# Fetching 42 of 1568 gather columns per pass row by row on SyncE and ScalarE

## Chip, cores and metric

One core of a Trainium2 chip runs one program. The metric is the device time of one execution in microseconds, of which the profile shows one execution in full. Times of kernels are medians of several executions.

## What is computed

A graph network over 12500 nodes of 64 features, 200000 edges sorted by destination, in four layers. Each layer normalises the node features (`h`), passes messages along the edges and adds the result to `x`. Three layers read one row of `h` per edge and sum (or take the maximum) over the edges of a node:

```python
# layer 1: per destination node the mean, max, min and std of h[src]
m = h[src]
s = segment_sum(m, dst); s2 = segment_sum(m * m, dst)
mx = segment_max(m, dst); mn = segment_min(m, dst)
# layer 2: per source node the sum of h[dst]
out = segment_sum(x[src], dst)        # called with the two ends exchanged
# layer 3: per destination node the sum over edges of relu(h[src] + We edge_attr + be)
messages = relu(x[row] + edge_attr @ We.T + be)
aggregated = segment_sum(messages, col)
```

## The kernel before

The edges, padded to 200704, lie as 128 lanes (partitions) of `TILES` = 1568 columns: column t holds edge t of every lane. A pass over the edges walks the columns in order, in 392 groups of `GRP` = 4 columns. The node features of the layer stand in a table in HBM, `htab`, one row of 256 bytes per node. Three passes work in this way: `pna_edges` (the maximum pass, line 1285), `sum_edges` (the sum pass, 1587) and `gine_edges` (the attribute pass, 1680). Between them lie node stages, which the change leaves alone.

In each pass the engines work on a group in turn, bound by semaphores, with four gather buffers (`PAR` = 4) and two store buffers:

- VectorE copies the four index columns of a group into a small tile (`sources`, lines 1327, 1616, 1739), four groups ahead.
- GpSimd issues one indirect DMA per column (`gather`, lines 1307, 1607, 1707): 128 rows of `htab` into `G[:, g, k, :]`, one per partition, by the index in `win`. It waits for the copy and for the buffer.
- In the maximum pass ScalarE squares and negates the gathered group (lines 1316, 1318). In the attribute pass SyncE loads 64 KB of edge attributes (1776), TensorE embeds them with `We` (1721), VectorE adds gather and embedding (1748) and ScalarE takes the relu (1731).
- VectorE runs along the columns (`runs`): each step is the step before times a gate plus the gathered row (1340 and 1344 on 128 features each, 1628 and 1760 on 64).
- SyncE stores the group's four running rows to HBM (1360, 1642, 1786).

`pipeline` (line 74) writes each engine's loop: the first 16 columns as static code, a hardware loop of 96 turns over 16 columns with addresses worked out in registers, and the last 16 as static code. `carry_over` (1222) then joins the lanes' ends. Elsewhere, line 562 loads three single rows of 4.5 KB into one partition each, and line 513 (`swap`) is issued on SyncE and ScalarE at the same time in the sorting stage.

Of the kernel before, what the change touches and what calls it, by code (L numbers as in the profile page):

```python
# [23 lines left out]
BF16 = mybir.dt.bfloat16  # L24
FP16 = mybir.dt.float16
I32 = mybir.dt.int32
ALU = mybir.AluOpType
# [10 lines left out]
BODY = 16  # L38
GRP = 4
PAR = BODY // GRP  # L40
ITERS = TILES // BODY
# [27 lines left out]
def at(i, g):  # L69

    return i + g // PAR, g % PAR


def pipeline(eng, *stages):

    depth = len(stages) - 1

    def body(i, first=False, last=False):  # L80
        if first:
            for g in range(depth):
                for j in range(g + 1):
                    stages[j](*at(0, g - j))
        for g in range(PAR):
            for j, stage in enumerate(stages):
                if not (last and g + depth - j >= PAR):
                    stage(*at(i, g + depth - j))

    body(0, first=True)  # L90
    with eng.Fori(1, ITERS - 1) as i:
        body(i)
    body(ITERS - 1, last=True)

# [10 lines left out]
def build(nc, x3, srcL, dstL, dstprev, typeL, attrT, w0, w1, b1r, gam, bet,  # L105
          weT, g1T, g1b, g2T, g2b, out):
    ctx = ExitStack()
    with ctx:
# [12 lines left out]
        def sems(name, n):  # L121
# [20 lines left out]
            {"row": sb(f"row_{o}", [P, TILES + BODY], I32), "gate": sb(f"gate_{o}", [P, TILES], BF16),  # L142
# [49 lines left out]
        pool_passed, pe_passed, sp_passed = sem("pool_passed"), sem("pe_passed"), sem("sp_passed")  # L192
# [4 lines left out]
        with ExitStack() as st:  # L197
# [15 lines left out]
            with nc.Block() as block:  # L213
# [51 lines left out]
                def _(dve):  # L265
# [17 lines left out]
                    for o in (by_dst, by_src):  # L283
                        step(dve.memset(o["row"][:, TILES:TILES + BODY], 0))
# [999 lines left out]

        def pna_edges():

            win_ready, gathered = sem("pe_win_ready"), sems("pe_gathered", PAR)
            parts_done, sum_done, max_done = sem("pe_parts"), sem("pe_sum"), sem("pe_max")
            sent = sems("pe_sent", 2)
            with ExitStack() as st:  # L1290
                def tmp(name, shape, dt=FP32):
                    return st.enter_context(nc.sbuf_tensor(unique(name), shape, dt))
                win = tmp("win", [P, PAR, GRP], I32)
                G = tmp("G", [P, PAR, GRP, 3 * F])
                Wo = tmp("Wo", [P, 2, GRP, 4 * F])
                out_v = r1.rearrange("(p t) f -> p t f", p=P)

                with nc.Block() as block:  # L1298
                    @block.gpsimd
                    def _(pool):  # L1300
                        def gather(i, g):
                            n = i * PAR + g
                            pool.wait_ge(win_ready, n + 1)
                            wait(pool, max_done, (n - PAR) * GRP + GRP)
                            pool.sem_inc(pool_passed, 1)
                            for k in range(GRP):
                                pool.indirect_dma_start(  # L1307
                                    G[:, g, k, F:2 * F], None, htab[0],
                                    bass.IndirectOffsetOnAxis(win[:, g, k:k + 1], 0)).then_inc(gathered[g], 16)
                        pipeline(pool, gather)  # L1310

                    @block.scalar
                    def _(act):
                        def parts(i, g):
                            act.wait_ge(gathered[g], i * (GRP * 16) + GRP * 16)
                            act.activation(G[:, g, :, 2 * F:3 * F], G[:, g, :, F:2 * F], ACT.Square  # L1316
                                           ).then_inc(parts_done, 1)
                            act.activation(G[:, g, :, 0:F], G[:, g, :, F:2 * F], ACT.Copy, scale=-1.0  # L1318
                                           ).then_inc(parts_done, 1)
                        pipeline(act, parts)  # L1320

                    @block.vector
                    def _(dve):

                        dve.memset(Wo[:, 1, GRP - 1, :], 0.0).then_inc(sum_done, 1)

                        def sources(n, g):
                            dve.tensor_copy(win[:, g, :], by_dst["row"][:, bass.ds(n * GRP, GRP)]  # L1328
                                            ).then_inc(win_ready, 1)

                        def runs(i, g):
                            n, b = i * PAR + g, g % 2
                            dve.wait_ge(parts_done, n * 2 + 2)
                            wait(dve, sent[b], (i * 2 + g // 2) * 16)
                            sources(n + PAR, g)
                            for k in range(GRP):
                                before = Wo[:, b, k - 1, :] if k else Wo[:, 1 - b, GRP - 1, :]
                                t = bass.ds(n * GRP + k, 1)
                                dve.wait_ge(sum_done, n * GRP + k + 1)
                                dve.scalar_tensor_tensor(Wo[:, b, k, 0:2 * F], before[:, 0:2 * F],  # L1340
                                                         by_dst["gate"][:, t], G[:, g, k, F:3 * F], ALU.mult, ALU.add
                                                         ).then_inc(sum_done, 1)
                                wait(dve, max_done, n * GRP + k)
                                dve.scalar_tensor_tensor(Wo[:, b, k, 2 * F:4 * F], before[:, 2 * F:4 * F],  # L1344
                                                         gate_max[:, t], G[:, g, k, 0:2 * F], ALU.add, ALU.max
                                                         ).then_inc(max_done, 1)

                        for g in range(PAR):
                            sources(g, g)
                        pipeline(dve, runs)  # L1350
# [236 lines left out]
        def sum_edges():  # L1587

            win_ready, gathered, sum_done, sent = (
                sem("se_win"), sems("se_gathered", PAR), sem("se_sum"), sems("se_sent", 2))  # L1590
            with ExitStack() as st:
                def tmp(name, shape, dt=FP32):
                    return st.enter_context(nc.sbuf_tensor(unique(name), shape, dt))
                win = tmp("win", [P, PAR, GRP], I32)
                G = tmp("G", [P, PAR, GRP, F])
                Wo = tmp("Wo", [P, 2, GRP, F])
                out_v = r2.rearrange("(p t) f -> p t f", p=P)
                with nc.Block() as block:
                    @block.gpsimd
                    def _(pool):  # L1600
                        def gather(i, g):
                            n = i * PAR + g
                            pool.wait_ge(win_ready, n + 1)
                            wait(pool, sum_done, (n - PAR) * GRP + GRP + 1)
                            pool.sem_inc(pool_passed, 1)
                            for k in range(GRP):
                                pool.indirect_dma_start(  # L1607
                                    G[:, g, k, :], None, htab[1], bass.IndirectOffsetOnAxis(win[:, g, k:k + 1], 0)).then_inc(gathered[g], 16)
                        pipeline(pool, gather)

                    @block.vector
                    def _(dve):

                        dve.memset(Wo[:, 1, GRP - 1, :], 0.0).then_inc(sum_done, 1)

                        def sources(n, g):
                            dve.tensor_copy(win[:, g, :], by_src["row"][:, bass.ds(n * GRP, GRP)]  # L1617
                                            ).then_inc(win_ready, 1)

                        def runs(i, g):  # L1620
                            n, b = i * PAR + g, g % 2
                            dve.wait_ge(gathered[g], i * (GRP * 16) + GRP * 16)
                            wait(dve, sent[b], (i * 2 + g // 2) * 16)
# [347 lines left out]
```

## Time and profile before

| | |
|---|---|
| median of 3 executions | 7696.96 us (7688.39 to 7697.41) |
| the profiled execution | 7693.33 us |
| its span, first to last instruction | 7691.6 us |
| GpSimd busy | 5267.0 us (68% of the span) |
| VectorE busy | 3269.7 us (43%) |
| TensorE busy | 1254.8 us (16%) |
| ScalarE busy | 796.2 us (10%) |
| DMA | 547.51 MB, 71 GB/s over the span |

Busy shares are means over stages with different limits, so the three passes are read one by one. A gather counts as busy on GpSimd while GpSimd writes its descriptors; its data lands later. Idle time is the time of an engine just before an instruction, with what ended it; "issue" means that nothing in the profile held it. SPq and ACTq are the instruction queues of SyncE and ScalarE, whose issues of DMAs are not counted as busy.

### The profile page before, as it was taken

How to read it: one execution, taken by the hardware profiler on the slowest of the kernel's cores; microseconds unless marked ns; L12 is line 12 of the kernel's file. 1: busy time of each engine (PE TensorE's matmuls, PEld its weight loads, DVE VectorE, ACT ScalarE, POOL GpSimd, SP SyncE). 2: the span in 40 equal slices, each digit the busy share in tenths (PEclk: the TensorE clock that was granted, in tenths of full speed). 3: DMA queues.
4: the chain of work that ended last, by engine and by line, in shares of the span. 5: the costliest groups of instructions: out<-in, count | busy, mean ns of one | idle time of the engine just before them, and what ended most of it. 6: DMA issues, size and time to landing. Idle time of an engine off the chain costs nothing. (4 is left out here: it accounts for less than half of the span.)

```text
span 7691.6 us, 63710 instructions
## 1 busy us (share of the span) xinstructions
PE 1254.8 (16%) x5607; PEld 1008.7 (13%) x5607; DVE 3269.7 (43%) x9536; ACT 796.2 (10%) x2386; POOL 5267.0 (68%) x5618
## 2 busy tenths in 40 slices
PE   0000830000000000510000000000033333333336
PEld 0000410000000000410000000000033333333333
DVE  9986864444444444652222222222233333333332
ACT  0001841111111111210000000000000000000001
POOL 5106657777777777627777777776577777777776
PEclk6555965555555555755555555555555555555555
DMA  1002013333333333212222222221122222222221
GB/s 47 6 21 60 0 65 127 128 128 129 126 129 127 129 127 129 79 35 52 52 52 53 52 52 52 52 53 48 41 65 65 65 66 65 65 65 66 65 65 44
DMA packets 366334, 547.51 MB, mean 71 GB/s; under 512 B 116158, under 2 KB 216638, under 8 KB 364673
## 3 DMA queue, kind: packets, MB, share of 16 engines
q1 hardware_dynamic: 198018, 361.11, 12.5%
q0 software_dynamic: 168000, 184.57, 12.3%
q10 hardware_dynamic: 288, 1.57, 0.1%
q14 instruction: 23, 0.18, 0.0%
q8 instruction: 5, 0.08, 0.0%
HBM read 217.13 MB, written 326.54 MB: 71 GB/s over the span
## 5 line engine op out<-in xcount | busy, mean ns | idle before, releaser
L1607 POOL DMA_INDIRECT G<-htab,win x1568 | 1494.5, 953 | 601.7 <-issue 476.0
L1307 POOL DMA_INDIRECT G<-htab,win x1568 | 1530.8, 976 | 523.3 <-issue 342.6
L1707 POOL DMA_INDIRECT G<-htab,win x1568 | 1493.3, 952 | 478.4 <-issue 416.3
L1721 PE MATMUL bank<-We,attr 33*128 33x64 f32 x3136 | 764.3, 422 | 1381.2 <-DMA attr<-attrT 1379.8
L1721 PEld LDWEIGHTS bank<-We,attr 33*128 33x128 f32 x3136 | 696.9, 324 | 1448.7 <-issue 820.8
L1241 PE MATMUL bank<-ident,Wo 128*128 128x128 f32 (+1 forms) x4 | 1.5, 414 | 4110.0 <-PEq L1298 2059.2
L1748 DVE TENSOR_TENSOR D<-G,bank 128x256 f32<-128x256 f32 x392 | 165.2, 421 | 1190.9 <-DMA G<-htab,win 1186.3
L1617 DVE COPY win<-row_src 128x4 int32 (+1 forms) x396 | 68.0, 172 | 1275.9 <-DMA G<-htab,win 1275.9
L1340 DVE SCALAR_TENSOR_TENSOR Wo<-Wo,gate_dst,G 128x128 f32<-128x128 f32 x1568 | 545.5, 348 | 19.2
L1344 DVE SCALAR_TENSOR_TENSOR Wo<-Wo,gate_max,G 128x128 f32<-128x128 f32 x1568 | 540.3, 345 | 0.1
L1241 PEld LDWEIGHTS bank<-ident,Wo 128*128 128x128 f32 (+1 forms) x4 | 0.6, 167 | 4110.6 <-issue 4110.6
L1628 DVE SCALAR_TENSOR_TENSOR Wo<-Wo,gate_src,G 128x64 f32<-128x64 f32 x1568 | 450.4, 287 | 182.2
L1328 DVE COPY win<-row_dst 128x4 int32 (+1 forms) x396 | 67.7, 172 | 1067.9 <-ACT G L1318 1067.9
L1760 DVE SCALAR_TENSOR_TENSOR Wo<-Wo,gate_dst,D 128x64 f32<-128x64 f32 x1568 | 448.9, 286 | 158.3 <-DVE Wo L1760 9.8
L581 POOL DMA_INDIRECT HY<-src_blocks,src_blk_i x98 | 116.5, 1189 | 386.6 <-DMA src_blocks<-HY 357.1
L970 POOL DMA_INDIRECT R<-r,win x294 | 295.3, 1004 | 120.0 <-issue 80.1
L1731 ACT ACTIVATE D<-D 128x256 f32<-128x256 f32 x392 | 163.3, 417 | 1824.9 <-DVE D L1748 1824.9
L1316 ACT ACTIVATE G<-G 128x256 f32<-128x256 f32 x392 | 163.1, 416 | 1743.0 <-DMA G<-htab,win 1743.0
L1254 ACT ACTIVATE lasts<-bank 64x128 f32<-64x128 f32 (+1 forms) x3 | 0.9, 308 | 2012.3 <-PE bank L1243 2012.3
L1139 ACT ACTIVATE prod<-bank,C 128x64 f32<-128x64 f32 x882 | 193.2, 320 | 51.0 <-PE bank L1119 50.7
L404 DVE TENSOR_TENSOR Z<-Z 128x1024 f32<-128x1024 f32 x156 | 191.1, 1225 | 5.3
L1119 PE MATMUL bank<-w,hT 128*128 128x384 bf16 x882 | 192.3, 327 | 0.0
(304 smaller groups left out, 2599.5 us busy)
## 6 DMA issues: line engine op xcount, KB each, us to landing
r<-Wo SPq DMA_DIRECT2D x392, 512.0 KB, 2.8
r<-Wo SPq DMA_DIRECT2D x784, 128.0 KB, 1.8
G<-htab,win POOLq DMA_INDIRECT x4704, 2.5
attr<-attrT SPq DMA_DIRECT2D x392, 64.0 KB, 1.9
htab<-HY SPq DMA_DIRECT2D x6, 1568.0 KB, 5.2
R<-r,win POOLq DMA_INDIRECT x294, 2.4
X<-x SPq DMA_DIRECT2D x1, 3136.0 KB, 10.8
out<-X SPq DMA_DIRECT2D x1, 3136.0 KB, 8.9
```

The costliest lines, as they stand in the source:

```text
L404: step(dve.tensor_tensor(outs[0], ins[0], ins[1], ALU.min))
L970: pool.indirect_dma_start(R[:, q, k, :], None, table, bass.IndirectOffsetOnAxis(win[:, q, k:k + 1], 0)).then_inc(fetched[q], 16)
L1119: mm = pe.matmul(bank[3 * k + c][:, 0:384], left, right[:, cols], start=q == 0, stop=q == 3)
L1139: act.activation(prod[:, b, k, r, :], bank[3 * k + c][:, o:o + F], ACT.Copy, scale=C[:, bass.ds(m, 1), r:r + 1].rearrange("p a r -> p (a r ...
L1307: pool.indirect_dma_start(G[:, g, k, F:2 * F], None, htab[0], bass.IndirectOffsetOnAxis(win[:, g, k:k + 1], 0)).then_inc(gathered[g], 16)
L1340: dve.scalar_tensor_tensor(Wo[:, b, k, 0:2 * F], before[:, 0:2 * F], by_dst["gate"][:, t], G[:, g, k, F:3 * F], ALU.mult, ALU.add).then_in ...
L1344: dve.scalar_tensor_tensor(Wo[:, b, k, 2 * F:4 * F], before[:, 2 * F:4 * F], gate_max[:, t], G[:, g, k, 0:2 * F], ALU.add, ALU.max).then_i ...
L1607: pool.indirect_dma_start(G[:, g, k, :], None, htab[1], bass.IndirectOffsetOnAxis(win[:, g, k:k + 1], 0)).then_inc(gathered[g], 16)
L1628: dve.scalar_tensor_tensor(Wo[:, b, k, :], before, by_src["gate"][:, bass.ds(n * GRP + k, 1)], G[:, g, k, :], ALU.mult, ALU.add).then_inc( ...
L1707: pool.indirect_dma_start(G[:, g, k, :], None, htab[2], bass.IndirectOffsetOnAxis(win[:, g, k:k + 1], 0)).then_inc(gathered[g], 16)
L1721: mm = pe.matmul(bank[b][:, k * F:k * F + F], attr[:, b, k * P:k * P + P], We[:, :], start=True, stop=True)
L1760: dve.scalar_tensor_tensor(Wo[:, b, k, :], before, by_dst["gate"][:, bass.ds(n * GRP + k, 1)], D[:, b, k, :], ALU.mult, ALU.add).then_inc( ...
```

## The change

Of every 28 groups, groups 8, 18 and 27 have three gathers instead of four. The rows of the fourth column are fetched by direct DMAs of one row each, 52 to 60 lanes by SyncE and 68 to 76 by ScalarE, into a tile `GR` of three columns. The ids of these columns are copied, transposed on TensorE, turned to integers by ScalarE, written to HBM and read back into one partition for each engine, at the start of each pass. Each engine then reads ids into registers and issues its rows a few per group, for the special column after the next one (and, at the start, for the first one as well). GpSimd's gathers are straight code over all 392 groups, read their indices from the full index tile, and have seven buffers. There are four store buffers, and the loops of the other engines go over 28 groups per turn.

The diff, cut to its core (the sum pass follows the same pattern; its ScalarE does nothing but fetch rows, in registers of 32):

```diff
-BODY = 16
 GRP = 4
-PAR = BODY // GRP
-ITERS = TILES // BODY
+GROUPS = TILES // GRP
+RING = 7
+SENT = 4
+PASSES = {"max": {"unroll": 28, "at": (8, 18, 27), "by_sp": 60},
+          "sum": {"unroll": 28, "at": (8, 18, 27), "by_sp": 56},
+          "attr": {"unroll": 28, "at": (8, 18, 27), "by_sp": 52}}
...
+    def columns(self, g):
+        return GRP - (g in self.at)
...
+    def share(self, i, g, lanes):
+        j = next(k for k, last in enumerate(self.at) if last >= g)
+        first = self.at[j - 1] + 1 if j else 0
+        length = self.at[j] - first + 1
+        k, quads = g - first, lanes // 4
+        todo = []
+        if isinstance(i, int) and i == 0 and j == 0 and k < length - 3:
+            todo.append((0, 0, 4 * (k * quads // (length - 3)), 4 * ((k + 1) * quads // (length - 3))))
+        if not (isinstance(i, int) and i * self.m + j + 1 == self.n):
+            todo.append((i * self.m + j + 1, (j + 1) % self.m,
+                         4 * (k * quads // length), 4 * ((k + 1) * quads // length)))
+        return todo
...
+        def list_columns(dve, apart, side_f):
+            for j, g in enumerate(apart.at):
+                dve.tensor_copy(side_f[:, j::apart.m],
+                                apart.order["row"][:, g * GRP + GRP - 1:TILES:apart.unroll * GRP]).then_inc(side_f_in, 1)
+        def turn_list(pe, apart, side_f, turn, copies):
+            pe.wait_ge(side_f_in, copies + apart.m)
+            pe.transpose(bank[7][0:apart.n, 0:P], side_f[:, :], ident[:, :]).then_inc(side_turned, 1)
+        def list_ids(act, apart, side_i, turn):
+            act.wait_ge(side_turned, turn + 1)
+            act.activation(side_i[:, :], bank[7][0:apart.n, 0:P], ACT.Copy).then_inc(side_i_in, 1)
+        def keep_list(sp, apart, side_i, ids, turn):
+            kept = side_list[turn * 56:turn * 56 + apart.n, :]
+            sp.wait_ge(side_i_in, turn + 1)
+            sp.dma_start(kept, side_i[:, :]).then_inc(side_out, 16)
+            sp.wait_ge(side_out, turn * 16 + 16)
+            for q, (lo, hi) in enumerate(((0, apart.by_sp), (apart.by_sp, P))):
+                sp.dma_start(ids[q:q + 1, 0:apart.n * (hi - lo)].rearrange("o (n w) -> o n w", w=hi - lo),
+                             kept[:, lo:hi].unsqueeze(0)).then_inc(side_in, 16)
+        def fetch_rows(eng, regs, table, ids, q, apart, i, g, GR, cols, landed):
+            lanes, lane_0 = (apart.by_sp, 0) if q == 0 else (apart.by_act, apart.by_sp)
+            for number, j, lo, hi in apart.share(i, g, lanes):
+                if hi > lo:
+                    eng.load(regs[0:hi - lo], ids[q:q + 1, bass.ds(number * lanes + lo, hi - lo)])
+                    for e in range(lo, hi):
+                        node = eng.snap(regs[e - lo], min_val=0, max_val=NPAD - 1)
+                        eng.dma_start(GR[lane_0 + e:lane_0 + e + 1, j, cols], table[bass.ds(node, 1), :]
+                                      ).then_inc(landed[j], 16)
 def pna_edges():
...
-                        def gather(i, g):
-                            n = i * PAR + g
-                            pool.wait_ge(win_ready, n + 1)
-                            wait(pool, max_done, (n - PAR) * GRP + GRP)
-                            pool.sem_inc(pool_passed, 1)
-                            for k in range(GRP):
+                        for n in range(GROUPS):
+                            g, r = n % U, n % RING
+                            wait(pool, max_done, (n - RING) * GRP + GRP)
+                            for k in range(apart.columns(g)):
+                                t = n * GRP + k
                                 pool.indirect_dma_start(
-                                    G[:, g, k, F:2 * F], None, htab[0],
-                                    bass.IndirectOffsetOnAxis(win[:, g, k:k + 1], 0)).then_inc(gathered[g], 16)
-                        pipeline(pool, gather)
+                                    G[:, r, k, own], None, htab[0],
+                                    bass.IndirectOffsetOnAxis(by_dst["row"][:, t:t + 1], 0)).then_inc(gathered[r], 16)
...
                         def parts(i, g):
+                            n, r, j = i * U + g, g % RING, apart.which(g)
+                            act.wait_ge(gathered[r], base[r] + apart.landed(i, g))
+                            square_and_negate(G[:, r, 0:apart.columns(g), :], last=j is None)
+                            if j is not None:
+                                act.wait_ge(rows_sp[j], i * (apart.by_sp * 16) + apart.by_sp * 16)
+                                act.wait_ge(rows_act[j], i * (apart.by_act * 16) + apart.by_act * 16)
+                                square_and_negate(GR[:, j, :], last=True)
+                            if isinstance(i, int) and i == 0 and g == 0:
+                                act.wait_ge(side_in, turn * 32 + 32)
+                            wait(act, max_done, apart.free(i, g) * GRP)
+                            act.sem_inc(act_passed, 1)
+                            fetch_rows(act, regs, htab[0], ids, 1, apart, i, g, GR, own, rows_act)
+                        pipeline(act, U, parts)
...
                         def runs(i, g):
-                            n, b = i * PAR + g, g % 2
+                            n, b, r, j = i * U + g, g % SENT, g % RING, apart.which(g)
                             dve.wait_ge(parts_done, n * 2 + 2)
-                            wait(dve, sent[b], (i * 2 + g // 2) * 16)
-                            sources(n + PAR, g)
+                            wait(dve, sent[b], (i * (U // SENT) + g // SENT) * 16)
                             for k in range(GRP):
-                                before = Wo[:, b, k - 1, :] if k else Wo[:, 1 - b, GRP - 1, :]
+                                before_it = Wo[:, b, k - 1, :] if k else Wo[:, (b - 1) % SENT, GRP - 1, :]
+                                row = G[:, r, k, :] if k < apart.columns(g) else GR[:, j, :]
                                 t = bass.ds(n * GRP + k, 1)
                                 dve.wait_ge(sum_done, n * GRP + k + 1)
...
+                        keep_list(sp, apart, side_i, ids, turn)
+                        sp.wait_ge(side_in, turn * 32 + 32)
+                        regs = [sp.alloc_register(f"max_sp{j}") for j in range(16)]
                         def store(i, g):
-                            n, b = i * PAR + g, g % 2
+                            n, b = i * U + g, g % SENT
                             sp.wait_ge(sum_done, n * GRP + GRP + 1)
                             sp.sem_inc(sp_passed, 1)
                             sp.wait_ge(max_done, n * GRP + GRP)
                             sp.sem_inc(sp_passed, 1)
                             sp.dma_start(out_v[:, bass.ds(n * GRP, GRP), :], Wo[:, b, :, :]).then_inc(sent[b], 16)
-                        pipeline(sp, store)
-                        for b in range(2):
-                            sp.wait_ge(sent[b], ITERS * PAR // 2 * 16)
-                carry_over(r1, 4 * F, Wo[:, 1, GRP - 1, :], by_dst, with_max=True)
+                            fetch_rows(sp, regs, htab[0], ids, 0, apart, i, g, GR, own, rows_sp)
+                        pipeline(sp, U, store)
...
 def gine_edges():
...
                         def message(i, g):
-                            n, b = i * PAR + g, g % 2
+                            n, b = i * U + g, g % 2
                             act.wait_ge(x_done, n + 1)
                             act.activation(D[:, b, :, :], D[:, b, :, :], ACT.Relu).then_inc(d_done, 1)
-                        pipeline(act, message)
+                            if isinstance(i, int) and i == 0 and g == 0:
+                                act.wait_ge(side_in, turn * 32 + 32)
+                            wait(act, x_done, apart.free(i, g))
+                            act.sem_inc(act_passed, 1)
+                            fetch_rows(act, regs, htab[2], ids, 1, apart, i, g, GR, own, rows_act)
+                        pipeline(act, U, message)
...
```

## Rows read from the trace of the kernel before

**Rows 1.** Busy time by stage; the maximum, sum and attribute pass.

```profile
core 0: us, PE busy (x) PEld busy (x) DVE busy (x) ACT busy (x) POOL busy (x), PEclk, DMA share, GB/s
1075.00:3084.00 2009.00, 0.00 (x0) 0.00 (x0) 924.87 (x3519) 282.17 (x782) 1530.76 (x1568) 0.50 0.39 127
3390.00:5362.00 1972.00, 0.00 (x0) 0.00 (x0) 516.15 (x1955) 0.00 (x0) 1494.44 (x1568) 0.50 0.21 52
5550.00:7522.00 1972.00, 764.34 (x3136) 696.86 (x3136) 624.30 (x2342) 162.86 (x391) 1493.30 (x1568) 0.50 0.26 65
```

**Rows 2.** The gather lines: count, shortest, median, longest in ns, first and last start.

```profile
L1307 POOL DMA_INDIRECT G<-htab,win x1568: 951/955/1270, 1075.6 to 3082.7; - x196
...
L1607 POOL DMA_INDIRECT G<-htab,win x1568: 947/952/1014, 3390.1 to 5361.1; - x196
...
L1707 POOL DMA_INDIRECT G<-htab,win x1568: 947/952/1013, 5550.4 to 7520.3; - x196
```

**Rows 3.** Timeline, GpSimd in the maximum and sum pass: start, duration, instruction, idle.

```profile
2000.12 1.05 POOL L1307 DMA_INDIRECT G<-htab,win  x1 [0.30 <-DVE win L1328]
...
2002.78 0.95 POOL L1307 DMA_INDIRECT G<-htab,win  x1 [0.30 <-issue]
...
4001.23 0.95 POOL L1607 DMA_INDIRECT G<-htab,win  x1 [0.30 <-issue]
```

**Rows 4.** Waits in total (us, times, longest); then a group by line.

```profile
ACT G L1316 <- DMA G<-htab,win: 1743.0, 392, 20.7
...
SPq L1641 <- DVE Wo L1628: 1701.7, 392, 8.8
...
L1740 DVE COPY win<-row_dst 128x4 int32 (+1 forms) x396 | 99.6, 257 | 0.0
```

**Rows 5.** Issues of one row each, line 562, SyncE: durations, then the timeline.

```profile
L562 SPq DMA_DIRECT2D Z<-w x3: 252/253/429, 694.9 to 695.6; - x3
...
694.88 1.02 SPq L562 DMA_DIRECT2D Z<-w  x3
```

**Rows 6.** A store on SyncE with its register instructions, and a lone load.

```profile
L1786 SPq DMA_DIRECT2D r<-Wo x392: 332/369/375, 5563.5 to 7525.9; - x196
L1786 SPq FUSED_REGOPS  x384: 37/43/47, 5584.1 to 7509.9; - x192
L1786 SPq MOVE r<-Wo x384: 29/29/37, 5584.2 to 7510.0; - x192
...
L1415 SPq DMA_DIRECT2D bias<-b1r x1: 425/425/425, 3102.0 to 3102.0; - x1
```

**Rows 7.** Timeline, SyncE: a store and the load behind it, dynamic, then static.

```profile
6308.27 0.37 SPq L1786 DMA_DIRECT2D r<-Wo  x1
6308.84 0.32 SPq L1776 DMA_DIRECT2D attr<-attrT  x1
...
7514.54 0.37 SPq L1786 DMA_DIRECT2D r<-Wo  x1
7514.96 0.42 SPq L1776 DMA_DIRECT2D attr<-attrT  x1
```

**Rows 8.** Timeline of the attribute pass, one group.

```profile
6310.88 1.94 PE L1721 MATMUL bank<-We,attr 33*128 33x64 f32 x8 [2.82 <-DMA attr<-attrT]
...
6311.10 0.42 DVE L1748 TENSOR_TENSOR D<-G,bank 128x256 f32<-128x256 f32 x1 [3.07 <-DMA G<-htab,win]
...
6311.51 0.32 DVE L1760 SCALAR_TENSOR_TENSOR Wo<-Wo,gate_dst,D 128x64 f32<-128x64 f32 x1
...
6311.99 1.12 DVE L1760 SCALAR_TENSOR_TENSOR Wo<-Wo,gate_dst,D 128x64 f32<-128x64 f32 x3 [0.16 <-DVE Wo L1760]
```

**Rows 9.** Issues of DMAs: count, KB each, median us from issue to landing.

```profile
attr<-attrT SPq DMA_DIRECT2D x392, 64.0 KB, 1.9
```

**Rows 10.** Line 513, issued on SyncE and ScalarE at once.

```profile
L513 SPq DMA_DIRECT2D Z<-Z x6: 508/583/621, 420.4 to 484.7; - x6
L513 ACTq DMA_DIRECT2D Z<-Z x6: 518/904/1208, 420.4 to 484.7; - x6
```

More of the change, by code:

```diff
@@ L1312, in _ @@
+                    @block.tensor
+                    def _(pe):
+                        turn_list(pe, apart, side_f, turn, copies)
                     @block.scalar
                     def _(act):
[L1314 to L1319 removed]
@@ L1320, in _, with square_and_negate @@
-                        pipeline(act, parts)
+                        list_ids(act, apart, side_i, turn)
+                        regs = [act.alloc_register(f"max_act{j}") for j in range(16)]
+                        def square_and_negate(a, last):
+                            square = act.activation(a[..., 2 * F:3 * F], a[..., own], ACT.Square)
+                            negate = act.activation(a[..., 0:F], a[..., own], ACT.Copy, scale=-1.0)
+                            if last:
+                                square.then_inc(parts_done, 1)
+                                negate.then_inc(parts_done, 1)
@@ L1587, in sum_edges @@
         def sum_edges():
-            win_ready, gathered, sum_done, sent = (
-                sem("se_win"), sems("se_gathered", PAR), sem("se_sum"), sems("se_sent", 2))
+            apart = edge_sum
+            turn, base, copies, _ = before["sum"]
+            U = apart.unroll
+            sum_done, sent = sem("se_sum"), sems("se_sent", SENT)
+            own = slice(0, F)
             with ExitStack() as st:
@@ L1609, in _ @@
-                        pipeline(pool, gather)
+                        for n in range(GROUPS):
+                            g, r = n % U, n % RING
+                            wait(pool, sum_done, (n - RING) * GRP + GRP + 1)
+                            for k in range(apart.columns(g)):
+                                t = n * GRP + k
+                                pool.indirect_dma_start(
+                                    G[:, r, k, :], None, htab[1],
+                                    bass.IndirectOffsetOnAxis(by_src["row"][:, t:t + 1], 0)).then_inc(gathered[r], 16)
@@ new lines, in _, with rows @@
+                    @block.tensor
+                    def _(pe):
+                        turn_list(pe, apart, side_f, turn, copies)
+                    @block.scalar
+                    def _(act):
+                        list_ids(act, apart, side_i, turn)
+                        regs = [act.alloc_register(f"sum_act{j}") for j in range(32)]
+                        act.wait_ge(side_in, turn * 32 + 32)
+                        def rows(i, g):
+                            wait(act, sum_done, apart.free(i, g) * GRP + 1)
+                            act.sem_inc(act_passed, 1)
+                            fetch_rows(act, regs, htab[1], ids, 1, apart, i, g, GR, own, rows_act_2)
+                        pipeline(act, U, rows)
@@ L1766, in _ @@
-                        pipeline(dve, add, runs)
+                        pipeline(dve, U, add, runs)
                     @block.sync
@@ L1786, in store @@
                             sp.dma_start(out_v[:, bass.ds(n * GRP, GRP), :], Wo[:, b, :, :]).then_inc(sent[b], 16)
-                        pipeline(sp, load, nothing, store)
-                        for b in range(2):
-                            sp.wait_ge(sent[b], ITERS * PAR // 2 * 16)
-                carry_over(r3, F, Wo[:, 1, GRP - 1, :], by_dst)
+                            if isinstance(i, int) and i == 0 and g == 0:
+                                sp.wait_ge(side_in, turn * 32 + 32)
+                            fetch_rows(sp, regs, htab[2], ids, 0, apart, i, g, GR, own, rows_sp)
+                        pipeline(sp, U, load, nothing, store)
+                        for b in range(SENT):
+                            sp.wait_ge(sent[b], GROUPS // SENT * 16)
+                carry_over(r3, F, Wo[:, SENT - 1, GRP - 1, :], by_dst)
         def gine_nodes():
```

230 lines of the change are left out of this document (135 added, 95 removed).

## Prediction

> **What bounds the kernel now.** I read the windows of the three edge passes first [rows 1]. They take 2009, 1972 and 1972 us, together 5953 of the span's 7691.6. GpSimd is busy for 1531, 1494 and 1493 us of them with 1568 gathers each; VectorE is busy for at most 925 us, ScalarE for 282. TensorE's granted clock is 0.50 (1.2 GHz) in all three, and no edit gives TensorE enough to do to change that.
>
> Then the gather lines [rows 2]. The median gather takes 0.952 us (0.955 in the maximum pass). From the first and last start the pitch is (3082.7 - 1075.6)/1567 = 1.281 us in the maximum pass, 1.258 in the sum pass and 1.257 in the attribute pass. The single gathers [rows 3] show the reason: 0.95 us, 0.30 us idle, and again, whether "issue" or VectorE's copy of the indices stands behind the idle time. So GpSimd never waits for anybody for long; the count of its gathers times this pitch is the pass. Who waits is the rest [rows 4]: ScalarE 1743 us for the gathers of the maximum pass, SyncE 1702 us for the sums of the sum pass.
>
> **What is removed: 42 gathers per pass.** Each comes at the pitch of its pass: 42 x 1.281 = 53.8 us, 42 x 1.258 = 52.8, 42 x 1.257 = 52.8, in all **159.4 us**. GpSimd then needs per 28 groups (109 gathers instead of 112) 139.6, 137.1 and 137.0 us, where it took 143.5, 140.9 and 140.8.
>
> **Written-out gathers, direct index columns, ring of seven, four store buffers.** These aim at waits that are not there. In sum and attribute pass the pitch is the 0.952 + 0.30 of a gather that waits for nothing, loop register work included, so they give 0; the copy `sources` leaves VectorE (0.26 us each in the attribute pass [rows 4]), which is idle half the time or more: 0. The maximum pass has 0.024 us more per gather (37 us in all). Its VectorE operations are 128 x 128 wide, and the gathers beside them are the long ones (1.05 us beside 0.95 [rows 3]). These operations stay, so I keep the 37 us; if they came from the index copies, up to 37 us more would go, and this sets the lower end. The first gather of a pass no longer waits for the copy: 1 us per pass, 3 in all.
>
> **What is added: rows on SyncE and ScalarE.** This decides the case, for 42 x 128 = 5376 rows per pass must be issued inside the time of GpSimd. Cost of one row, from the nearest rows:
> - the issue: line 562 issues three DMAs of one row each; the second and third take 0.252 and 0.253 us, and three take 1.02 us, so 0.043 us lies between two [rows 5]. A 128-partition store takes 0.33 to 0.37 [rows 6], the upper end.
> - the address in a register: between a store and the attribute load behind it lie 8.84 - 8.27 - 0.37 = 0.20 us where the address is dynamic and 0.05 where it is not [rows 7]; the 0.20 hold one fused register instruction and one move [rows 6]. A row has the same two. So 0.25 + 0.20 = 0.453 us.
> - the id read from SBUF into a register: the trace has no such instruction. Below: a move, 0.03. Above: as much as the whole register work in front of an issue, 0.20. The code reads 4 to 20 ids with one instruction, so I take 0.067, near the register instructions.
>
> That makes **0.52 us per row**, with 0.48 to 0.65 as bounds. Per 28 groups:
> - ScalarE: 204, 216 and 228 rows: 106, 112 and 119 us. Its own work, by estimate from the register rows (activations run beside the sequencer, only their waits and issue count): 0.5, 0.2 and 0.35 us per group, 14, 6 and 10 us. Sum **120, 118 and 128 us**, against GpSimd's 139.6, 137.1 and 137.0.
> - SyncE: 180, 168 and 156 rows: 94, 87 and 81 us. A store is 0.37 + 0.20 + a wait of about 0.08 = 0.65 (0.75 with the second wait of the maximum pass), the attribute load 0.55 more: 21, 18 and 34 us. Sum **115, 106 and 115 us**.
>
> Both fit beside GpSimd. The nearest is ScalarE in the attribute pass, where 0.558 us per row fills the time; in the sum pass it is 0.61, in the maximum pass 0.62.
>
> **Waits that this adds.** Behind SyncE's rows stand its own stores, and in the attribute pass the next load. There a loop closes over two groups: load to landing 1.9 us, embedding 1.94, add 0.42, four run steps 1.6, then store 0.65 and 5.6 rows 2.9 [rows 8, 9]: 9.4 us, 4.7 per group, against GpSimd's 137.0/28 = 4.89. It fits with 4%. Behind ScalarE's rows stand the parts (maximum) and the relu (attribute), for which VectorE waits; the ring of seven lets GpSimd run some 34 us ahead, so a burst costs nothing and only the average counts.
>
> **The start of a pass.** The first special column is due at group 8, and its rows come in the first six groups together with two thirds of the next column's. In the attribute pass ScalarE has 76 + 51 rows there, 66 us, after some 10 us for the list's way through TensorE, ScalarE, HBM and back. GpSimd meets its ring at group 13 to 15, 64 to 74 us in. I put 9 us of stall there, 4 in the maximum pass (68 + 45 rows) and none in the sum pass, where ScalarE waits for nobody: 13 us, with 0 and 30 as ends.
>
> **Sum.** 7693.3 (the profiled execution; the median of the three runs is 7697.0, 0.05% above) - 159.4 - 3 + 13 = 7544. I say **7545 us**, 2% less.
>
> **Rivals.**
> 1. *The attribute pass becomes ScalarE's or SyncE's.* At 0.58 us per row ScalarE needs 132 + 10 = 142 us there, 1.2 more than before per 28 groups, and SyncE's loop comes to 4.8 per group; the other two passes keep their gain: 7693 - 53.8 - 52.8 + 14 x 1.2 + 13 = **7617**. For it: the margins of 4 and 7% are smaller than the doubt in the row's cost. Against it: the issue and its register work are both measured.
> 2. *Slower: the row costs over 0.61 us.* Before, the three passes took 425.2 us per 28 groups; ScalarE needs 648 rows x c + 29, which is the same at c = 0.611. From there every pass goes at ScalarE's pace. One way: SyncE and ScalarE issue at once and hinder each other. Line 513 does so, with 0.51 us at the least on both queues, against 0.33 to 0.43 for lone issues [rows 5, 6, 10]. A factor of 1.4 on 0.253 gives c = 0.62 and 14 x (431 - 425) + 13 = 97 us more, 7790. The other way: each id read costs the 0.20 us of the register work, c = 0.65: ScalarE 147, 146 and 158 us, 14 x 25.4 = 356 us more and 13 for the starts, **8062**. Against the first: line 513 moves 256 KB per issue, whose descriptors fill the queues, and a row is 256 bytes. Against the second: several ids come with one instruction.
>    The Trainium skill speaks for the second: "Runtime: NRT & Kernel Launch", Instruction fetch mechanics, says that a register load is about 200 ns per register even in bulk. By that rule a row is an estimated 0.653 us and the sum is the 8062 of this rival. No row here shows a register load, so it keeps its chance.
> 3. *The gathers get longer.* 0.024 us more per gather is what wide VectorE work does to them in the maximum pass. If the many small writes into SBUF do the same in all passes, 3 x 1526 x 0.024 = 110 us come back: **7655**.
> 4. *It does not do what it says*, for example since the straight code of 1526 gathers is fetched late and eats the gain: **7693**. Against it: 0.95 us per instruction leaves much time to fetch.
>
> **Chances.** Forecast 0.53, first rival 0.18, second 0.20, third 0.06, fourth 0.03. A measurement of this kernel can tell about 0.2%, 15 us. Faster by more: 0.53 + 0.18 + most of the third = 0.76. Within 0.2%: 0.05. Slower: 0.19. The range for 8 in 10 takes in the forecast, the first and third rivals, and the lower end of a maximum pass that also loses its 37 us: **7510 to 7700**.
>
> **What would show it.** Right: three gather lines with 1526 gathers each, a pitch of 1.28, 1.26 and 1.26, idle time still "issue"; passes of about 1957, 1920 and 1928 us; issues of rows of 0.25 us on both queues at a spacing of about 0.5; the wait for the attribute load and for ring places only in the first 80 us of a pass. Wrong: GpSimd waiting for VectorE through a whole pass (second rival in all three, first rival in the attribute pass alone), VectorE or ScalarE waiting for `GR<-htab`; row issues of 0.35 us and more, or a register load of 0.2 us per id; gathers of a median above 0.97 (third). What would break the prediction is a row above 0.56 us.

## The result, and the profile after

| | before | after |
|---|---|---|
| median of four runs, us | 7696.60 (7688.39 to 7697.41) | 7737.56 (7729.85 to 7741.65) |
| profiled execution, span | 7691.6 | 7732.1 |
| ratio to before | 1 | 1.0060 [1.0047, 1.0072] |

The forecast was 7545 us with 7510 to 7700 as its range. The kernel became slower by 0.6%, outside the range and on the other side.

First the windows of the three edge passes of the kernel after, with the columns of [rows 1], and its three gather lines, with those of [rows 2]:

```profile
1074.00:3038.00 1964.00, 0.41 (x1) 0.11 (x1) 862.31 (x3132) 290.95 (x865) 1480.42 (x1526) 0.50 0.41 132
3337.00:5257.00 1920.00, 0.40 (x1) 0.11 (x1) 446.10 (x1568) 0.27 (x1) 1452.81 (x1526) 0.50 0.22 55
5440.00:7551.00 2111.00, 754.07 (x3097) 687.98 (x3097) 575.18 (x1976) 161.37 (x388) 1453.46 (x1527) 0.50 0.25 62
```
```profile
L1422 POOL DMA_INDIRECT G<-htab,row_dst x1526: 949/955/1797, 1074.6 to 3035.6; - x191
...
L1743 POOL DMA_INDIRECT G<-htab,row_src x1526: 947/952/1010, 3337.6 to 5254.9; - x191
...
L1863 POOL DMA_INDIRECT G<-htab,row_dst x1526: 946/952/1012, 5440.7 to 7548.2; - x191
```

The first two passes did what was forecast, from first to last gather:

| pass | before | forecast | after | after - before |
|---|---|---|---|---|
| maximum | 2007.1 | 1957 | 1961.0 | -46.1 |
| sum | 1971.0 | 1920 | 1917.3 | -53.7 |
| attribute | 1969.9 | 1928 | 2107.5 | +137.6 |

The stretches between and around the passes give another -9.9 and +12.6 us (the latter behind the last gather, 171.3 before and 183.9 after). The sum is 40.5 us, the difference of the spans. The 12.6 us belong to the attribute pass as well: in the first experiment below this last stretch is 168.5. So all of the loss lies in the attribute pass, and there GpSimd's busy time fell with the count of gathers, as in the other two. It waits.

The waits of the kernel after (engine, tile and line waited at, what it waited for: us in total, times, longest):

```profile
ACT D L1891 <- DVE D L1911: 1520.8, 306, 8.5
PE bank L1878 <- DMA attr<-attrT: 1361.3, 389, 10.6
DVE D L1911 <- PE bank L1878: 1319.8, 377, 8.8
...
POOL G L1863 <- issue: 425.3, 1367, 2.7
...
POOL G L1863 <- DVE D L1911: 222.2, 148, 5.6
```
and of SyncE's queue, with the same wait in the kernel before below it:
```profile
SPq L1949 <- DVE Wo L1925: 328.6, 213, 4.2
```
```profile
SPq L1785 <- DVE Wo L1760: 1432.9, 390, 9.1
```

Read them as a ring. GpSimd waits for VectorE's add to free a place (148 times, 222 us). Before, the add waited for the gather [rows 8]; now it waits for the embedding of TensorE (377 of 392 groups). TensorE waits for the attribute load, and the load is issued by SyncE. Nobody in this ring is full: SyncE still waits 328.6 us for sums, ScalarE 1520.8 for adds. A ring in which everybody waits is a latency loop, and one stretch of the timeline shows it (start, duration, queue or engine, line, instruction, times; in brackets the idle time before it):

```profile
6491.45 0.33 SPq L1940 DMA_DIRECT2D attr<-attrT  x1
...
6493.34 1.97 PE L1878 MATMUL bank<-We,attr 33*128 33x64 f32 x8 [2.13 <-DMA attr<-attrT]
6493.59 0.39 SPq L1950 DMA_DIRECT2D r<-Wo  x1
...
6494.93 1.55 SPq L1395 DMA_DIRECT2D GR<-htab  x4
6495.55 0.42 DVE L1911 TENSOR_TENSOR D<-G,bank 128x256 f32<-128x256 f32 x1 [2.23 <-PE bank L1878]
6495.89 1.54 DVE L1925 SCALAR_TENSOR_TENSOR Wo<-Wo,gate_dst,D 128x64 f32<-128x64 f32 x4
...
6496.68 0.32 SPq L1940 DMA_DIRECT2D attr<-attrT  x1
...
6497.68 0.38 SPq L1950 DMA_DIRECT2D r<-Wo  x1
...
6499.23 3.22 SPq L1395 DMA_DIRECT2D GR<-htab  x8
...
6502.66 0.32 SPq L1940 DMA_DIRECT2D attr<-attrT  x1
```

The load at 6491.45 feeds the matmuls at 6493.34, and these the add at 6495.55. In VectorE's program the runs of the group before stand behind this add, and they feed the store at 6497.68. Behind the store stand eight rows, and only then, at 6502.66, comes the load of the group after next, 11.2 us after the first. The loop closes over two groups because SyncE's program has the load only two groups ahead of the store; the number of attribute buffers, two as well, does not set it, as the first experiment shows. The load at 6496.68 belongs to the other group under way; the other loop runs through the same queue.

Term by term, from the starts in the timeline, as means over groups 40 to 369 of the attribute pass, in us:

| | forecast | after | before |
|---|---|---|---|
| load to first matmul | 1.9 | 1.98 | 2.00 |
| embedding | 1.94 | 1.95 | 1.95 |
| end of embedding to first run step (wait and add) | 0.42 | 0.58 | 3.58 |
| runs | 1.6 | 1.55 | 1.55 |
| sum ready to store issued | in 0.65 | 0.82 | 0.24 |
| store | 0.65 | 0.38 | 0.37 |
| rows with their id reads, to the load after next | 2.9 | 3.60 | 0.37 |
| sum, two groups | 9.4 | 10.86 | 10.06 |
| per group | 4.7 | **5.43** | 5.03 |

Before, 3.58 us stood in the third line because the pass was not this loop's: it went at GpSimd's pace of 5.03 per group, and the slack collected at the add. After, GpSimd alone would need 137.0/28 = 4.89 per group; the loop needs 5.43.

### The profile page after: what moved, and what is told of

The parts are those of the page before. It is cut to its first block and busy times, and to the rows that moved or that the text cites. A ratio compares the mean times of both kernels' runs of the same rounds, so it can differ in the third digit from the quotient of the medians.

```text
span 7732.1 us, 107700 instructions
## 1 busy us (share of the span) xinstructions
PE 1251.5 (16%) x5610; PEld 1005.7 (13%) x5610; DVE 3092.2 (40%) x8397; ACT 806.1 (10%) x2474; POOL 5132.7 (66%) x5492
## 5 line engine op out<-in xcount | busy, mean ns | idle before, releaser
L1863 POOL DMA_INDIRECT G<-htab,row_dst x1526 | 1452.9, 952 | 655.7 <-issue 425.3
L1743 POOL DMA_INDIRECT G<-htab,row_src x1526 | 1452.8, 952 | 589.2 <-issue 465.1
L1422 POOL DMA_INDIRECT G<-htab,row_dst x1526 | 1480.4, 970 | 526.7 <-issue 422.0
L1780 DVE SCALAR_TENSOR_TENSOR Wo<-Wo,gate_src,G 128x64 f32<-128x64 f32 x1526 | 434.9, 285 | 1469.3 <-DMA G<-htab,row_src 1293.6
L1472 DVE SCALAR_TENSOR_TENSOR Wo<-Wo,gate_dst,G 128x128 f32<-128x128 f32 x1526 | 529.1, 347 | 1100.2 <-DMA r<-Wo 780.3
L1891 ACT ACTIVATE D<-D 128x256 f32<-128x256 f32 x392 | 163.2, 416 | 1961.9 <-DVE D L1911 1520.8
L1436 ACT ACTIVATE G<-G 128x256 f32<-128x256 f32 x392 | 160.9, 410 | 1663.7 <-DMA G<-htab,row_dst 1238.8
L459 DVE TENSOR_TENSOR Z<-Z 128x1024 f32<-128x1024 f32 x156 | 191.1, 1225 | 5.3
L460 DVE TENSOR_TENSOR Z<-Z 128x1024 f32<-128x1024 f32 x156 | 189.9, 1218 | 0.0
L1437 ACT ACTIVATE G<-G 128x256 f32<-128x256 f32 x392 | 154.3, 394 | 0.0
```

The costliest lines, as they stand in the source:

```text
L459: step(dve.tensor_tensor(outs[0], ins[0], ins[1], ALU.min))
L1422: pool.indirect_dma_start(G[:, r, k, own], None, htab[0], bass.IndirectOffsetOnAxis(by_dst["row"][:, t:t + 1], 0)).then_inc(gathered[r], 16)
L1472: dve.scalar_tensor_tensor(Wo[:, b, k, 0:2 * F], before_it[:, 0:2 * F], by_dst["gate"][:, t], row[:, F:3 * F], ALU.mult, ALU.add).then_inc ...
L1743: pool.indirect_dma_start(G[:, r, k, :], None, htab[1], bass.IndirectOffsetOnAxis(by_src["row"][:, t:t + 1], 0)).then_inc(gathered[r], 16)
L1780: dve.scalar_tensor_tensor(Wo[:, b, k, :], before_it, by_src["gate"][:, bass.ds(n * GRP + k, 1)], row, ALU.mult, ALU.add).then_inc(sum_don ...
L1863: pool.indirect_dma_start(G[:, r, k, :], None, htab[2], bass.IndirectOffsetOnAxis(by_dst["row"][:, t:t + 1], 0)).then_inc(gathered[r], 16)
```

## Experiments

Theory A: the attribute pass is the loop through SyncE's queue. Theory B: ScalarE, with its 228 rows per 28 groups, delays the relu. Theory C: the row fetches disturb transfers or engines. "Before" in each ratio is the kernel before on the same chip. Three chips were used, on which it took 7683.82, 7704.98 and 7680.97 us, so runs are compared by their ratios and not by their microseconds.

**The load one group earlier.** The stages of SyncE are set apart by one more empty stage. The same loads, stores and rows remain, but the load of a group is issued ahead of the rows of one more group, and the loop through the store closes over three groups instead of two. The attribute buffers stay at two.

```diff
-                        pipeline(sp, U, load, nothing, store)
+                        pipeline(sp, U, load, nothing, nothing, store)
```

> Theory A, the loop through SyncE: the attribute load stands behind the rows on SyncE, and only two loads are ever ahead, so the time of the rows is part of a loop of load, landing, embedding, add, runs, store, rows, load over two groups. With the load issued one group earlier (the same two attribute buffers) the rows leave that loop. The attribute pass then goes at GpSimd's pace: 14 x 137.0 plus a start of some 10 us, about 1930 us against 2107, and the kernel takes 7737 - 178 = about 7560 us. Theory B, ScalarE's rows hold up the relu: nothing on ScalarE changes, so 7737. Theory C, all instructions of the pass are slower (contention): 7737.

Measured: 7532.86 us, 0.9812 [0.9795, 0.9828] of before. The gather line and the wait lines of this kernel:

```profile
L1863 POOL DMA_INDIRECT G<-htab,row_dst x1526: 947/952/1012, 5446.1 to 7364.3; - x191
its engine sat idle before it (us, times) until:
  issue: 463.0, 1518
```
```profile
DVE D L1911 <- DMA G<-htab,row_dst: 872.2, 292, 3.9
...
DVE D L1911 <- PE bank L1878: 190.9, 75, 8.9
```

The pass takes 1918.2 us, 1.258 per gather: the price of [rows 2] to the last digit. GpSimd's idle time is "issue" again, and the add waits for gathers 292 times and for TensorE 75 times, where it was 377. In the loop's terms the load after next now goes out 1.25 us ahead of the store instead of 3.60 behind it, and 3.16 us of slack are back at the add. One empty stage is worth 1.0060 - 0.9812 = 2.5%, 191 us. With ScalarE's rows and all fetches unchanged, B and C fall.

The same kernel once more:

> The kernel of e1_load_ahead beside the next on one chip: 0.981 of the kernel before.

Measured: 7533.36 us, 0.9813 [0.9799, 0.9826].

**No rows in the attribute pass alone.** A flag takes the special columns out of one pass: all 1568 columns are gathered, no ids are read, no rows fetched.

```diff
-          "attr": {"unroll": 28, "at": (8, 18, 27), "by_sp": 52}}
+          "attr": {"off": True, "unroll": 28, "at": (8, 18, 27), "by_sp": 52}}
```

> In the attribute pass alone GpSimd gathers all 1568 columns again and nobody fetches rows there; ring, store buffers and written-out code stay. Theories A and B: the whole loss came with the rows of this pass, which now takes 1568 x 1.257 = 1971 us, the time of before; the other two passes keep their 106 us; the kernel takes 7737 - 137 = about 7600 us. If the loss came from the other parts of the change in this pass (long loops, ring, written-out gathers), the pass stays above 2050 us and the kernel near 7700.

Measured: 7581.83 us, 0.9870 [0.9854, 0.9887]. The pass runs from 5440.4 to 7409.3, 1968.9 us, as before; the other two keep their gain. So the loss came with the rows of this one pass and the code that fetches them, and not with its ring, its store buffers or its written-out gathers.

**No rows anywhere.** The same flag in all three passes leaves the ring of seven, four store buffers, written-out gathers and the missing index copies.

> No rows in any pass: GpSimd gathers all 1568 columns three times. What is left of the change is the ring of seven, four store buffers, the written-out gathers and the missing index copies. The prediction put all of them at 0, apart from 3 us at the starts: 7690 to 7697 us. If the 0.024 us more per gather of the maximum pass came from VectorE's index copies, its pitch falls from 1.281 to 1.257 us and the kernel to 7657.

Measured: 7680.02 us, 0.9996 [0.9986, 1.0006]. The gather line of its maximum pass (its lines stand three further down):

```profile
L1425 POOL DMA_INDIRECT G<-htab,row_dst x1568: 951/955/1112, 1074.7 to 3078.2; - x196
```

Its pitch is 2003.5/1567 = 1.279 us, against 1.281 before. Together, without rows, these four parts are worth nothing, as forecast, and the 0.024 us more per gather in the maximum pass don't come from the index copies: these are gone and it is still there.

**More and fewer rows on SyncE.** If the loop sets the pass, its time follows SyncE's share, whatever ScalarE has.

```diff
-          "attr": {"unroll": 28, "at": (8, 18, 27), "by_sp": 52}}
+          "attr": {"unroll": 28, "at": (8, 18, 27), "by_sp": 64}}
```

> In the attribute pass 64 lanes of a special column by SyncE and 64 by ScalarE, instead of 52 and 76. SyncE gets 36 rows more per 28 groups, 1.3 per group, ScalarE as many fewer. Theory A: 1.3 x 0.42 = 0.54 us more in each turn of the loop over two groups, 0.27 per group, 392 groups: 106 us more, about 7840. Theory B: ScalarE is relieved of 36 x 0.38 = 14 us per 28 groups, so the pass falls to GpSimd's pace and the kernel to 7560 to 7600. Theory C: no difference, 7737.

Measured: 7883.23 us, 1.0261 [1.0244, 1.0278]; the pass takes 2245.6 us, 138 more. The sign is that of Theory A; the size is above the 106 expected, which took 0.42 us for a row.

```profile
DVE D L1911 <- PE bank L1878: 1531.6, 388, 9.8
```

The other way, with by_sp 40:

> In the attribute pass 40 lanes by SyncE, 88 by ScalarE. Theory A, the loop through SyncE: 64 lanes cost 0.38 us per group more than 52, so 40 should give 0.38 back, 5.43 - 0.38 = 5.05 us per group, still above GpSimd's 4.89; the pass comes to about 1980 us and the kernel to about 130 to 145 us less than the changed kernel on the same chip. Theory B, ScalarE: it gets 36 rows more, 14 us per 28 groups, and the kernel gets slower by up to 190 us.

Measured: 7635.47 us, 0.9915 [0.9898, 0.9931]; the pass takes 1999.9 us. The gain on the changed kernel is 1.0062 - 0.9915 = 1.5%, some 114 us, where 130 to 145 were expected. The loop sums to 11.60 us at 64, 10.86 at 52 and 10.18 at 40, that is 5.81, 5.43 and 5.09 per group. 12 rows per column are 36 per 28 groups, 1.29 per group; they lengthen the loop by 0.74 and 0.68 us, 0.53 to 0.57 per row. ScalarE had fewer rows where the kernel got slower and more where it got faster: B has the wrong sign. At 40 ScalarE does begin to show: from the end of the embedding to the first run step it is 1.01 us instead of 0.58, and one wait line that had 8 entries before now has 174:

```profile
DVE Wo L1925 <- ACT D L1891: 243.6, 174, 12.0
```

The changed kernel itself, beside these on the same chip:

> The changed kernel once more, beside the next runs on the same chip: 1.006 of the kernel before, attribute pass some 2107 us.

Measured: 7749.78 us, 1.0062 [1.0045, 1.0079].

**How full is SyncE when the loop is open?** The earlier load, with by_sp 60 in the attribute pass (180 rows per 28 groups instead of 156).

> The load one group earlier as in e1_load_ahead, and 60 lanes by SyncE in the attribute pass. Theory A: the rows are out of the loop, so their number counts only when SyncE is full: 180 x 0.42 + 28 x 0.9 for reading ids + 34 for stores and loads = 135 us against GpSimd's 137. The kernel takes what e1_load_ahead took, 0.981 of the kernel before, within 20 us. Were the rows still in a loop, 8 lanes more would cost some 0.25 us per group, 100 us.

Measured: 7598.44 us, 0.9860 [0.9844, 0.9877], 0.5% more than with 52. That was missed. The wait of SyncE for sums has vanished:

```profile
SPq L1949 <- DVE Wo L1925: 10.8, 8, 2.1
```

5.09 us per group, 142.6 per 28, are here SyncE's own work, so 180 rows, stores and loads fill it. With the forecast's 34 us for the 28 stores and loads, a row with its id read and its share of the loop turns is (142.6 - 34)/180 = 0.60 us, where 0.52 was taken. At 52 SyncE needs 34 + 156 x 0.60 = 128 of 137.0 us: it fits, but with 7% instead of 16%. The waits of SyncE in the attribute pass of the first experiment, 122.8 us for sums and 8.0 for TensorE out of 1918, are 7% too.

**Smaller ring and two store buffers, with the rows.**

```diff
-RING = 7
-SENT = 4
+RING = 4
+SENT = 2
```

> As e1_load_ahead, with the ring of four groups and the two store buffers of the kernel before. With no rows they are worth nothing (e3_no_rows). With rows, SyncE comes late at the start of a pass (15 rows and more per group, 66 us for six groups where GpSimd takes 29) and by 2.5 us at each turn of the long loop, and stores come late. A ring of four covers 20 us instead of 34: 15 us more at each start, and a little at each turn: 30 to 60 us more than e1_load_ahead, about 0.987. If ring and store buffers have no work even here: 0.981.

Measured: 7609.93 us, 0.9878 [0.9862, 0.9895], against 0.9812 with seven and four: 0.7%. From first to last gather the passes take 1999.2, 1928.5 and 1937.0 us (1964.5, 1916.3 and 1918.2 with seven and four). So ring and buffers are worth nothing without rows (together with the written-out gathers and the missing index copies) and some 0.7% with them, about half of it in the maximum pass. Which of the two numbers earns it was not tried apart.

**Fewer rows on SyncE in both passes** (maximum 60 to 52, attribute 52 to 48), with the earlier load:

> As e1_load_ahead, with 52 instead of 60 lanes by SyncE in the maximum pass and 48 instead of 52 in the attribute pass. e6_ahead_sp60 showed SyncE full at 60 lanes in the attribute pass. In the maximum pass GpSimd waits 59 us for VectorE and VectorE 780 us for a stored buffer, so SyncE's stores come late there; 24 rows fewer per 28 groups give SyncE 12 us. If these late stores cost the pass anything, its 1961 us fall towards the 1526 x 1.279 = 1952 that the gathers need: 10 us less, 0.980 or a little under. If ScalarE, with 24 rows more in front of its squares, becomes late, the pass gets longer instead. In the attribute pass nothing changes.

Measured: 7533.83 us, 0.9808 [0.9794, 0.9821], the same as without it. The maximum pass takes 1959.9 us, where it took 1964.5 and 1963.2 in the two profiles without it. SyncE has room now:

```profile
SPq L1490 <- DVE Wo L1472: 209.0, 161, 6.4
```
Without it there were 7 such waits of 17.1 us together: SyncE was all but full in that pass, and GpSimd did not feel it: it waited 54.3 us for this pass's sums with 60 lanes and 55.8 with 52. Of the 10 us that might have been gained the pass shows 3 to 5, and the kernel nothing clear of the noise. The best version of all is that with the earlier load alone, 1.9% faster than before and 2.5% faster than the change.

## Why the prediction was wrong, point by point

- **What bounded the kernel: right.** GpSimd's count times its pitch. Where the loop is opened, all three passes go at 1.288, 1.257 and 1.258 us per gather.
- **42 gathers removed per pass, 159.4 us: right.** The kernel with the earlier load takes 0.9812 of the kernel before. For the 7696.6 us of the forecast's chip this is 7552, 7 above the forecast for the change. That it comes so near is no merit of the change as built, which lacked the empty stage.
- **Ring, store buffers, written-out gathers, copies at 0: right alone, wrong together.** The forecast credited the ring of seven with absorbing bursts, but gave no price for its absence; that is 0.7%.
- **The 37 us of the maximum pass: right to keep them.** They don't come from the copies.
- **Starts of passes, 13 us (9, 4, 0): wrong in detail.** With the loop open, the attribute pass has no stall at its start worth counting: 1525 x 1.257 = 1916.9 of its 1918.2 us. The maximum pass has its 4 us (4.7 us idle before its 52nd gather, of which 0.30 is the usual), and 13 longer idle times of 0.45 to 2.3 us later on, 10 us in all above the usual; the sum pass has none.
- **Issue 0.25 + register work 0.20: too high.** The lines of the row fetch in the attribute pass:

```profile
L1395 ACTq DMA_DIRECT2D GR<-htab x3030: 213/214/536, 5499.9 to 7498.7; - x190
...
L1395 SPq DMA_DIRECT2D GR<-htab x2071: 224/228/291, 5500.2 to 7499.7; - x189
```
  Eight rows in a run take 3.22 us on SyncE and 3.09 us on ScalarE, so from row to row (3.22 - 0.23)/7 = 0.43 and (3.09 - 0.21)/7 = 0.41; 0.453 was taken.
- **The id read, 0.067 per row: too low.** One load per group and column fetches 4 to 16 ids:

```profile
L1392 ACTq TENSOR_LOAD <-ids x371: 482/722/1248, 5500.6 to 7494.6; - x186
...
L1392 SPq TENSOR_LOAD <-ids x370: 462/672/1129, 5502.7 to 7497.8; - x185
```
  SyncE's load of four ids at 6494.1 takes 0.64 us and that of eight at 6498.2 takes 0.85; over the whole window the means are 0.61 (223 loads of four) and 0.90 (145 of eight), which is 0.33 us and 0.07 per id. On ScalarE loads of 4, 8, 12 and 16 ids take 0.48, 0.72, 0.96 and 1.25: 0.24 us and 0.06 per id. The id itself was guessed right; the 0.24 (ScalarE) and 0.33 us (SyncE) of each load instruction were not, and make it 0.11 to 0.15 per row on SyncE and 0.08 to 0.12 on ScalarE. The Trainium skill ("Runtime: NRT & Kernel Launch", Instruction fetch mechanics) has about 200 ns per register even in bulk; for ids that lie side by side in SBUF the trace does not agree, it shows 0.06 to 0.07 more for each. The second rival, whose other way was 0.20 per id, falls.
- **The failed step: the loop of 9.4 us per two groups, "it fits with 4%".** The path of the loop was found and drawn correctly; its terms were mis-sized, and it measured 10.86, that is 5.43 per group where GpSimd would need 4.89. So GpSimd waited through the pass. The terms by the table above: rows with their reads 3.60 instead of 2.9; the store's lateness 0.82 with 0.38 for the store itself, 1.20 instead of 0.65; the add 0.58 instead of 0.42. Together 0.70 + 0.55 + 0.16 = 1.41 of the 1.46 us missing.
- **Why the rows cost 0.70 more though a row was sized right.** From the end of a store to the next load the timeline above has 6496.68 - 6493.98 = 2.70 us with four rows and 6502.66 - 6498.06 = 4.60 with eight. Over groups 40 to 369 the means are 2.78 (200 times, four rows) and 4.65 (118 times, eight rows, no turn of the loop among them): 0.47 for each further row, and 0.91 that every group pays once (the load instruction, address work before and behind it, the attribute load's own). The forecast had a price per row (0.52) and none per group, although 0.20 of it stood in [rows 7] and the same stretch took 0.37 before without any row. With 5.57 rows the two numbers give 0.91 + 2.61 = 3.52, and the turns of the loop, below, 0.09 more: about the 3.60 measured. They also come near a full SyncE's 0.60: 0.47 + 28 x 0.91/180 = 0.61.
- **The store's lateness** was taken as 0.08 of waiting and some register work. But two loops, of the even and of the odd groups, share one queue, and where eight rows stand in it the sum is often ready before SyncE is back. The trace of the kernel after shows it: from the end of the runs to the store pass 0.30 us where four rows stood before it (199 times), 1.45 where eight did (118), and 3.57 where eight rows and a turn of the loop did (12).
- **The first rival: right place, wrong size.** It named the attribute pass as ScalarE's or SyncE's, but priced it by ScalarE's fill, 1.2 us per 28 groups; the loop lost 28 x (5.43 - 5.03) = 11. The forecast's own upper bound for a row, 0.65, gives only 0.13 x 5.57 = 0.7 us more, 5.06 per group and (5.06 - 4.89) x 392 = 67 us, 7612. So the range failed not by a bound of the row but by what had no bound: the price per group and the lateness. The breaking point named, a row above 0.56 us, was passed if the price per group is counted in (0.47 + 0.91/5.57 = 0.63). But the lateness alone would have been enough: 9.4 + 0.55 is 4.98 per group, against 4.89.
- **Rivals three and four: no.** The median gather stays 0.955 and 0.952 us, and three passes without rows but with straight code take the time of before.

## What to carry to other kernels

When work is added to an in-order queue, write down for each instruction behind it after how many groups its loop closes, which the order of the program can set as well as the buffers do, and sum that loop at the upper bound of every term, with what is paid once per group beside what is paid per piece; free time on the queue says nothing of it. If the loop has less to spare than the doubt of its terms, ask for one more stage of lead first: here it cost one empty stage and was worth 2.5%. Buffers and rings that measure as worthless before such a change may be worth something after it (0.7% here).

## What the runs showed of the hardware

- **Single-row issues on two queues at once don't hinder each other.** At 6497.24 ScalarE issues eight rows in 3.09 us, and SyncE at 6499.23 eight in 3.22; the two overlap. Over the attribute pass the mean from row to row within a run is 0.43 us on SyncE and 0.38 on ScalarE (the first row of a run, which takes longer on ScalarE, left out), whether the other queue issues a row within 0.45 us or not, to 0.01. The fear taken from line 513 [rows 10] was for issues of 256 KB.
- **Long straight loops pay at each turn.** The three loops are unrolled over 28 groups, and the kernel after has this on the page, among the DMA queues (packets, MB, share of 16 engines); before it was 23 packets and 0.18 MB:

```profile
q14 instruction: 887, 7.27, 0.3%
```
  One turn on SyncE in the maximum pass (timeline, then the branch and the first instruction behind it):

```profile
1376.39 0.65 SPq L1395 DMA_DIRECT2D GR<-htab  x2
1380.46 0.40 SPq L1493 DMA_DIRECT2D r<-Wo  x1
```
```profile
L94 SPq COMPARE_BRANCH  x1: 58/58/58, 1377.2 to 1377.2; - x1
L94 SPq FUSED_REGOPS  x1: 64/64/64, 1380.0 to 1380.0; - x1
```
  From the branch to the next instruction pass 1380.0 - 1377.2 - 0.06 = 2.7 us. In the attribute pass such gaps take 27 us over 11 of its 12 turns, 2.45 each, against 0.2 per turn before; behind the twelfth, where the loop is left and nothing is jumped to, pass 0.05. The Trainium skill ("Runtime: NRT & Kernel Launch", Instruction fetch mechanics) says that a taken branch out of the prefetched window waits for its code to be fetched; the trace agrees, and gives it a size. At one turn in 28 groups it is some 2% of SyncE's time. With the earlier load the same turns are there and GpSimd does not wait, so by themselves they cost the kernel nothing. No run isolated their share in the loss of the attribute pass; by an estimate from the figures above, a turn puts 2.4 us on the rows and 2.1 on the next store (3.57 instead of 1.45, above), which is 12 x 4.5/330 = 0.16 of the loop's 1.46 us, and without it the loop would still stand at 5.35 per group.
